# Node stages of a graph network on one Trainium2 core: operands stacked to 128 rows, two layers multiplied into one, biases on GpSimd

### Which function is being tuned?

```python
h = silu(concat(edge, x[src], x[dst]) @ W1_msg + b1_msg)
mean = segment_sum(h @ W2_msg + b2_msg, dst) / (1e-6 + count)
x = layernorm(x + silu(concat(x, mean) @ W1_upd + b1_upd) @ W2_upd + b2_upd)

source = segment_sum(concat(x[i], stf), i) / max(cnt, 1)     # every node also has an edge to itself
near = relu(segment_sum(concat(x[j], ef, et) @ W1.T + b1, i))
x = layernorm(x + concat(near, source) @ W2.T + b2)
```

### Which lines change?

In the first node stage the summed messages are divided by their count first, and the message's second layer is multiplied into the update's first (`w_in`, made once on the chip). `x` and the scaled sum stand side by side in `stack`, so that one transposition of 128 columns and one product over 128 rows take the place of two of each. `y` and `z` (the own-node part of the output, stored instead of `x1`) come from one product of 128 columns. The bias terms are made by GpSimd. ScalarE writes `y` into `src_y`, which replaces its zeroing and the addition of `y_tab`. In the second node stage two pairs of operands are stacked likewise, the product with `x1` is gone, and GpSimd adds three terms. GpSimd adds the time unit and the own edge to `src_sum` at the start of `sum_neighbours`. Most of the added lines, and few of those removed:

```diff
+        z_dram = nc.dram_tensor("z_dram", (NB * P, D), F32, kind="Internal").ap()
...
+        stacks = sb("stacks", [P, 2, D])
         src_y = sb("src_y", [P, NB, D])
...
+UPDATE_STEPS = ("cnt", "rcnt", "frac", "scale", "in_t", "in_c", "upd1", "pre", "silu", "hu_t", "hu_c", "upd2", "res",
+                "ln_sum", "ln_mean", "ln_cen", "ln_sq", "ln_var", "ln_eps", "ln_sqrt", "ln_rec", "ln_out",
+                "x1_t", "x1_c", "yz", "z", "y", "y_1", "y_rest", "y_2", "y_3")
+FINISH_STEPS = ("n13", "n2", "cnt", "cmax", "rcnt", "n2m", "n13_t", "n13_c", "emb", "sum", "relu",
+                "rn_t", "rn_c", "out", "res",
+                "ln_sum", "ln_mean", "ln_cen", "ln_sq", "ln_var", "ln_eps", "ln_sqrt", "ln_rec", "ln_out")
 
...
+        last = pe.transpose(h.bank[1 + half][:, at * P:(at + 1) * P], src[:, k, :, :].rearrange("p m d -> p (m d)"),
+                            ident[:, :])
+    return last
+
+
+def multiply_wide(pe, h, weight):
+
+    for k in range(KB):
+        last = pe.matmul(h.bank[0][:, k * D:(k + 1) * D], h.wide[:, k * P:(k + 1) * P], weight, start=True, stop=True)
+    return last
+
+
+def copy_wide(dve, h):
+
+    for half, (k0, kn) in enumerate(HALVES):
+        last = dve.tensor_copy(h.wide[:, k0 * P:(k0 + kn) * P], h.bank[1 + half][:, 0:kn * P])
+    return last
 
 
 def layernorm_first(dve, h, q):
@@ -1236,24 +1255,40 @@
...
 
 
-def layernorm_second(dve, h, q, per_store):
+def layernorm_second(dve, h, q, stored):
...
             def phase(e, f, g):
                 if f and e + 2 < GROUPS_N:
+                    f.turns.wait_after(sp, e // 2, "scale")
+                    load(f, e + 2)
                     f.turns.wait_after(sp, e // 2, "res")
-                    load(f, e + 2)
+                    sp.dma_start(f.stack[:, :, 0, :], node_rows(x_rows, e + 2)).then_inc(x_loaded[f.z], 16)
                 if g:
+                    g.turns.wait_after(sp, (e - 1) // 2, "z")
+                    sp.dma_start(node_rows(z_dram, e - 1), g.zrow[:, :, :]).then_inc(g.stored, 16)
                     g.turns.wait_all(sp, (e - 1) // 2)
...
+                    sp.dma_start(node_rows(y_dram, e - 1),
+                                 table[:, group_blocks(e - 1), :, :].rearrange("p k a d -> p k (a d)")).then_inc(g.stored, 16)
...
+            sp.dma_start(w_twice[0:D, :], columns(W2M)).then_inc(weights, 16)
+            sp.dma_start(w_twice[D:P, :], columns(W2M)).then_inc(weights, 16)
+            sp.dma_start(w_mean[:, :], columns(U1B)).then_inc(weights, 16)
+            for h in chains:
                 load(h, h.z)
-            sp.dma_start(w[:, :], wts).then_inc(weights, 16)
-            sp.dma_start(bb[:, :, :].rearrange("p a d -> p (a d)"), bias.to_broadcast([P, 7 * D])).then_inc(weights, 16)
+            sp.dma_start(w_yz[:, 0:D], columns(V1A)).then_inc(weights, 16)
+            sp.dma_start(w_yz[:, D:2 * D], columns(Z2B)).then_inc(weights, 16)
...
+            for half, (n13, rn) in enumerate(((V1B, Z2A), (V1C, Z2C))):
+                pool.dma_start(stacks[half * D:(half + 1) * D, 0, :], columns(n13)).then_inc(stacked, 16)
+                pool.dma_start(stacks[half * D:(half + 1) * D, 1, :], columns(rn)).then_inc(stacked, 16)
...
+                    if e == 0:
+                        pool.wait_ge(w_done, 2)
+                        pool.wait_ge(biases, 16)
+                    f.turns.wait_after(pool, p, "frac")
+                    pool.tensor_tensor(f.pre_bias[:, :, :], b2_in[:, :, :].to_broadcast([P, KB, D]),
+                                       f.frac[:, :].unsqueeze(2).to_broadcast([P, KB, D]), ALU.mult).then_inc(f.side, 1)
+                    pool.tensor_tensor(f.x_bias[:, :, :], f.stack[:, :, 0, :], broad(B2U), ALU.add).then_inc(f.side, 1)
+                    pool.wait_ge(f.side, p * 4 + 1)
+                    pool.sem_inc(f.turns.passed, 1)
+                    pool.tensor_tensor(f.pre_bias[:, :, :], f.pre_bias[:, :, :], broad(B1U), ALU.add).then_inc(f.side, 1)
+                if g:
+                    g.turns.wait_after(pool, q, "ln_out")
+                    pool.tensor_tensor(g.z_bias[:, :, :], g.res[:, :, :], broad(C2), ALU.add).then_inc(g.side, 1)
+
+            phases(chains, phase)
+            pool.wait_ge(stacked, 4 * 16)
+            pool.sem_inc(chains[0].turns.passed, 1)
+
+        @block.tensor
+        def _(pe):
+            pe.wait_ge(weights, 7 * 16)
+            pe.wait_ge(biases, 16)
+            pe.transpose(bank[0][0:D, 0:P], w_twice[:, :], ident[:, :])
+            pe.transpose(bank[0][0:D, P:2 * P], bb[:, B2M, :], ident[:, :]).then_inc(w_moved, 1)
+            pe.wait_ge(w_moved, 2)
+            pe.matmul(bank[1][:, 0:D], w_t[:, :], w_mean[:, :], start=True, stop=True)
+            pe.matmul(bank[1][:, D:2 * D], b2_t[:, :], w_mean[:, :], start=True, stop=True).then_inc(w_moved, 1)
+            pe.wait_ge(w_done, 2)
...
+                    f.turns.wait_before(pe, p, "in_t")
+                    transpose_pairs(pe, f, f.stack, ident).then_inc(f.turns.sem, 1)
...
+                    f.turns.wait_before(pe, p, "upd1")
+                    multiply_wide(pe, f, w_in[:, :]).then_inc(f.turns.sem, 1)
+                if g:
+                    g.turns.wait_before(pe, q, "yz")
+                    for k in range(KB):
+                        half, at = (0, k) if k < HALVES[1][0] else (1, k - HALVES[1][0])
+                        last = pe.matmul(g.bank[1 + half][:, at * P:(at + 1) * P], g.wide[0:D, k * P:(k + 1) * P],
+                                         w_yz[:, :], start=True, stop=True)
+                    last.then_inc(g.turns.sem, 1)
...
+                    multiply_blocks(pe, f.bank, [(f.wide[0:D, :], w_hu[:, :])]).then_inc(f.turns.sem, 1)
...
+                if g:
+                    g.turns.wait_before(act, q, "y")
+                    for half, (k0, kn) in enumerate(HALVES):
+                        last = act.activation(src_y[:, (e - 1) * KB + k0:(e - 1) * KB + k0 + kn, :],
+                                              g.pairs[half][:, :, 0, :], ACT.Copy)
+                    last.then_inc(g.turns.sem, 1)
...
+            dve.wait_ge(w_moved, 1)
+            dve.tensor_copy(w_t[:, :], bank[0][0:D, 0:P])
+            dve.tensor_copy(b2_t[:, :], bank[0][0:D, P:2 * P]).then_inc(w_moved, 1)
+            dve.wait_ge(w_moved, 3)
+            dve.tensor_copy(w_in[D:P, :], bank[1][D:P, 0:D]).then_inc(w_done, 1)
+            dve.tensor_copy(b2_in[:, 0, :], bank[1][:, D:2 * D]).then_inc(w_done, 1)
...
+                y = src_y[:, group_blocks(e - 1), :]
+                parts = [table[:, group_blocks(e - 1), a, :] for a in range(PARTS)]
+                if f:
+                    dve.wait_ge(f.loaded, p * 16 + 16)
+                    dve.wait_ge(x_loaded[f.z], p * 16 + 16)
+                    f.turns.wait_before(dve, p, "cnt")
+                    dve.tensor_scalar(f.sc[:, 0, :], f.acc[:, :, ACC_COUNT], 1e-6, None, ALU.add).then_inc(f.turns.sem, 1)
+                    f.turns.wait_before(dve, p, "rcnt")
...
+                    dve.tensor_tensor(f.frac[:, :], f.acc[:, :, ACC_COUNT], f.sc[:, 1, :], ALU.mult).then_inc(f.turns.sem, 1)
+                    f.turns.wait_before(dve, p, "scale")
+                    dve.tensor_tensor(f.stack[:, :, 1, :], f.acc[:, :, ACC_H:ACC_H + D], f.per_node(1), ALU.mult)\
+                        .then_inc(f.turns.sem, 1)
...
+                    f.turns.wait_before(dve, p, "in_c")
+                    copy_wide(dve, f).then_inc(f.turns.sem, 1)
...
+                    layernorm_second(dve, g, q, None)
+                    g.turns.wait_before(dve, q, "x1_c")
+                    copy_blocks(dve, g.bank, g.wide[0:D, :]).then_inc(g.turns.sem, 1)
...
+                    dve.wait_ge(f.side, p * 4 + 3)
+                    f.turns.wait_before(dve, p, "pre")
+                    dve.tensor_tensor(f.b[:, :, :], f.ps, f.pre_bias[:, :, :], ALU.add).then_inc(f.turns.sem, 1)
...
+                    dve.wait_ge(g.side, q * 4 + 4)
+                    dve.wait_ge(g.stored, q * 32 + 32)
+                    g.turns.wait_before(dve, q, "z")
+                    for half, (k0, kn) in enumerate(HALVES):
+                        last = dve.tensor_tensor(g.zrow[:, k0:k0 + kn, :], g.pairs[half][:, :, 1, :],
+                                                 g.z_bias[:, k0:k0 + kn, :], ALU.add)
+                    last.then_inc(g.turns.sem, 1)
...
+                    g.turns.wait_before(dve, q, "y_1")
+                    dve.tensor_copy(parts[0], y).then_inc(g.turns.sem, 1)
+                    g.turns.wait_before(dve, q, "y_rest")
+                    dve.tensor_tensor(g.a[:, :, :], y, parts[0], ALU.subtract).then_inc(g.turns.sem, 1)
+                    g.turns.wait_before(dve, q, "y_2")
+                    dve.tensor_copy(parts[1], g.a[:, :, :]).then_inc(g.turns.sem, 1)
+                    g.turns.wait_before(dve, q, "y_3")
+                    dve.tensor_tensor(parts[2], g.a[:, :, :], parts[1], ALU.subtract).then_inc(g.turns.sem, 1)
```

(204 more changed lines are left out.)

110 lines of the change are left out of this document (20 added, 90 removed).

### Where does the old version spend its time?

The page is one execution under the profiler, slowest core; times in us unless marked ns, Lnnn a source line. Parts: engine busy times, 40 slices in busy tenths (PEclk is TensorE's granted clock), DMA queues, the critical chain, the costliest instruction groups (busy, mean ns, idle before and its releaser), DMA issues. The chain is left out here.

```text
span 5211.5 us, 201927 instructions
## 1 busy us (share of the span) xinstructions
PE 4479.9 (86%) x82850; PEld 4400.4 (84%) x82850; DVE 3462.4 (66%) x5450; ACT 2720.8 (52%) x4612; POOL 1933.3 (37%) x1750
## 2 busy tenths in 40 slices
PE   3089999999999999999999999999956788898755
PEld 3089999999999999999999999999945788888754
DVE  4667676767676767676767767675434777777654
ACT  0156565656555656565656656565501566666500
POOL 0565555555554545454554545454000000000000
PEclk9999999999999999999999999999955899999855
DMA  9487777767776767776777777776311000000110
GB/s 394 155 269 240 234 239 235 240 223 240 228 230 218 236 220 235 225 235 221 236 228 222 236 220 239 225 236 212 94 41 29 16 9 10 9 9 10 24 39 18
DMA packets 466863, 896.23 MB, mean 172 GB/s; under 512 B 111431, under 2 KB 344129, under 8 KB 463601
## 3 DMA queue, kind: packets, MB, share of 16 engines
q1 hardware_dynamic: 372065, 602.89, 37.8%
q0 software_dynamic: 92752, 250.20, 14.1%
q10 hardware_dynamic: 1152, 29.90, 1.3%
HBM read 576.81 MB, written 306.04 MB: 169 GB/s over the span
## 5 line engine op out<-in xcount | busy, mean ns | idle before, releaser
L618 POOL DMA_INDIRECT dealt_dram<-dense,idx x1612 | 1819.7, 1129 | 1601.0 <-issue 1346.8
L674 ACT ACTIVATE tcopy<-bank 128x512 bf16<-128x512 bf16 x2600 | 1541.0, 597 | 1317.1 <-PE bank L798 1296.5
L752 PE MATMUL bank<-xin,oh 128*128 128x194 bf16 x7800 | 1146.9, 255 | 20.0 <-issue 16.9
L777 PE MATMUL bank<-xin,oh 128*128 128x194 bf16 x7644 | 1106.1, 253 | 0.3 <-issue 0.3
L726 PE MATMUL bank<-wa_parts,tcopy 128*128 128x64 bf16 x15600 | 891.9, 194 | 6.1 <-issue 5.9
L795 PE MATMUL bank<-ident_b,oh 128*128 128x128 bf16 x5200 | 753.8, 227 | 162.4 <-ACT tcopy L674 69.1
L917 DVE TENSOR_TENSOR oh<-keys,iota_slot 128x1280 bf16<-128x1280 bf16 x520 | 498.4, 958 | 567.8 <-PE bank L755 563.4
L1656 ACT ACTIVATE n_adj<-bank 128x512 bf16<-128x512 f32 x1040 | 594.2, 597 | 289.8 <-PE bank L1672 289.3
L777 PEld LDWEIGHTS bank<-xin,oh 128*128 128x128 bf16 x7644 | 680.3, 118 | 1.5 <-issue 0.4
L723 PE MATMUL bank<-xdw,tcopy 128*128 128x64 bf16 x7800 | 659.5, 194 | 5.5 <-issue 5.5
L752 PEld LDWEIGHTS bank<-xin,oh 128*128 128x128 bf16 x7800 | 643.8, 121 | 23.6 <-issue 19.5
(11 more groups left out here) (222 smaller groups left out, 8664.5 us busy)
## 6 DMA issues: line engine op xcount, KB each, us to landing
xin<-dealt_dram SPq DMA_DIRECT2D x520, 730.0 KB
dense<-edges SPq DMA_DIRECT2D x153, 768.0 KB
dense<-edges SPq DMA_DIRECT2D x51, 672.0 KB
dealt_dram<-src_sum ACTq DMA_DIRECT2D x8, 3650.0 KB, 59.3
dealt_dram<-dense,idx POOLq DMA_INDIRECT x1612
acc_dram<-dwin POOLq DMA_DIRECT2D x54, 130.0 KB
acc_dram<-src_sum SPq DMA_DIRECT2D x5, 1300.0 KB, 53.0
xdw<-xd_dram SPq DMA_DIRECT2D x52, 96.0 KB, 5.9
```

Source lines behind the costliest of these rows:

```text
L618: pool.indirect_dma_start(out=dealt[body % U], in_=dense[:, r, j, :], in_offset=None, out_offset=bass.IndirectOffsetOnAxis(ap=idx[:, body ...
L674: act.activation(tcopy[:, t % RT, :], tb[t % 2][:, 0:2 * P].bitcast(BF16), ACT.Copy)\
L752: pe.matmul(db[q][:, 0:W], rcv, edge_part(t, a), start=(b == 0 and a == 0), stop=(b == SELF and a == PARTS - 1), skip_group_check=True)
L777: last = pe.matmul(sbk[use % 2][:, b % 2 * W:(b % 2 + 1) * W], oh[:, c % RO, 0, :, k], edge_part(t, a), start=(q == 0 and a == 0), stop=(q ...
```

### How fast was the old version?

| What | Value |
|---|---|
| median time | 5200.41 us |
| the profiled execution: its time, its span | 5213.19 us, 5211.5 us |
| busy share of the span: TensorE, VectorE, ScalarE, GpSimd | 86%, 66%, 52%, 37% |
| first node stage, by the granted clock of 20 us stretches | about 3,790 to 4,060 us |
| neighbour sums | about 4,060 to 4,925 us |
| second node stage | about 4,925 to 5,211 us |

### What was predicted before the run?

The prediction took the chain of TensorE and VectorE taking turns to set both node stages' pace, with no engine full. It summed 63 + 122 - 5 - 5 = 175 us less, predicting 5025 us, range 4975 to 5080.

### Faster or slower?

Run time went down by 3.7%.

The changed kernel takes 5007.26 us (median of 4 runs, 5003.57 to 5024.71) against 5201.13 us before (5198.17 to 5202.99): a ratio of 0.9634, 95% interval 0.9612 to 0.9657, 194 us less.

What follows compares the result with a forecast made beforehand.

Steps and rivals of the forecast that it cites:

- the second stage: Second node stage: 16 to 17 us less a phase after part overlaps, or about 122 us less over the stage.
- the first stage: First node stage: 9 us less a phase from TensorE, VectorE and hand-overs, 63 us less over seven phases.
- the start of the neighbour sums: Start of the neighbour sums: GpSimd's additions to `src_sum` may delay them by up to 5 us.
- preparing the multiplied weights: Multiplying the message's second layer into the update's first on the chip: costs about 5 us once.
- 3.5 us for TensorE: First node stage, per phase: 63 TensorE instructions become 42 at 0.25 us, 5 us less, with 1.5 us back.
- 4 us for VectorE: First node stage, per phase: two 0.61 us copies and about five 0.62 us steps leave VectorE, together 4 us.
- 1.5 for hand-overs: First node stage, per phase: some eight hand-overs between engines at 0.2 us add 1.5 us to the saving.
- 70 TensorE instructions becoming 28: Second node stage, per phase: fewer TensorE instructions at 0.20 us each save 8.5 us.
- The term for VectorE: Second node stage, per phase: ten copies become four (3.7 us); about nine 0.62 us steps leave or shrink (5.5 us).
- The doubled width: First node stage, per phase: seven TensorE instructions twice as wide; 1.5 us of the 5 us saving comes back.
- its additions in the node stages: GpSimd's additions in both node stages: if 1 to 1.5 us each, they hide behind VectorE's layer norm and copies.
- the strongest way to a slower kernel: Both node stages wait for three chained GpSimd additions over 6 us each; other costs add 25 us: 5225 us; slower 0.03.

### Why was the prediction right, and where its sizes were off?

**The main cause.** The forecast was 5025 us, faster, because the node stages are a chain in which TensorE and VectorE take turns; 5007.26 us were measured, 194 us less than before. The main cause is TensorE work taken off that chain by stacking two operands to 128 rows and dropping products: with TensorE's old number of instructions put back into the changed kernel, and nothing else, it took 5123.46 us against 5010.66 us for the changed kernel beside it, 43.7 us more in the first node stage and 75.8 us in the second. VectorE's shorter work is the second cause: with 47.6 us of its time put back into the second stage that stage took 47.3 us longer (197.69 against 150.38 us). In the first stage VectorE's part was not tried. The mechanism was the forecast's, and what it had wrong are sizes: the second stage gave 18.8 us more than forecast and the first 5.2 more, while the start of the neighbour sums cost 2.0 more.

**The first stage: the right sum from two errors.** The prediction said 63 us less, minus 5 for preparing the multiplied weights; 63.2 us were measured with the preparation in it, whose own steps took 2.8 us (3811.99 to 3814.82 us). For each of seven phases it held 3.5 us for TensorE, from 63 instructions becoming 42, and the trace has 52.6/7 = 7.5: the 63 and 42 are calls in the source, while the trace's records fell from 688 to 449, 34 a phase. It held 4 us for VectorE and 1.5 for hand-overs, and VectorE's busy time fell only by 16.3/7 = 2.3 us; it would have been about 3.5 without two steps that grew by 1.24 us together beside GpSimd. The two errors cancelled: that the sum came out near is luck.

**The second stage: a mis-sized term.** The prediction said "at 99.4/490 = 0.20 us" that 70 TensorE instructions becoming 28 are 8.5 us less a phase, and 122 us for the stage; 140.8 us were measured. The term that was mis-sized is TensorE's, by its count: every product of fp32 operands is two instructions in the trace, so 105 became 42 in each group, 88.5 us less of TensorE in the stage, 12.6 us a phase. The price of 0.20 us was one of the trace's instructions, and it was multiplied by calls in the source; the 490 under it, over seven groups, are 70 for the products alone, without the 35 transpositions. The term for VectorE, about 9 us a phase (3.7 for copies and 5.5 for steps), is close to 58.5/7 = 8.4. For overlap the prediction took its 17.7 us a phase down to 16 to 17, and seven times that is 112 to 119 us, not the 122 it put into its sum. Its phase of about 34 us was 38.2 and 35.4 us in two phases of the trace; nothing in the sum hung on it. The discount was barely needed: the two engines' savings add up to 147.0 us, and 140.8 came.

**The doubled width: not paid.** In the first stage 1.5 us a phase were set aside for products of 128 columns; their instructions took 0.239 us against 0.230 for 64 columns, 0.13 us for the 14 of a phase.

**GpSimd: the waiting was right, the side effect was missed.** The prediction gave its additions in the node stages 1 to 1.5 us each and let them hide. They took 0.9 to 1.45 us, and in a middle phase of the second stage nothing waited for them. But two of VectorE's layer-norm steps in the first stage, which ran beside them, went from 0.62 to 1.26 and 1.22 us. With the biases made by VectorE in its waits for TensorE the two were back at 0.62 us and the kernel took 4997.57 us, 13 us less than the changed one (5010.66); the stages' traces account for 10.4 of it. So this part of the change cost time instead of saving it.

**The start of the neighbour sums.** Up to 5 us were allowed for GpSimd's additions to the sums; 7.0 us were lost, since VectorE's first instruction took 12.40 us beside an addition of 12.37 us. With the additions left out it took 0.23 us, and this place was 7.8 us shorter. The Trainium skill, "SBUF — State Buffer", section "SBUF: two separate sides", says that GpSimd and some VectorE instructions (those in a mode that uses two ports, or with two inputs in SBUF beside a GpSimd instruction that reads SBUF) need one shared pair of ports, and that whichever starts first holds it for the whole instruction while the other blocks. The trace agrees: GpSimd's addition began at 3998.42 us, VectorE's instruction 0.05 us later, and they ended within 0.1 us of each other. No run shows the mode of VectorE's instruction.

**The rival that did not come.** By the strongest way to a slower kernel, three chained GpSimd additions of over 6 us each would have kept the pace of both stages as it was; the longest in the node stages had a mean of 1.45 us.

### What carries over to other kernels?

Where two engines alternate on one chain, a microsecond taken from either can count nearly in full, although each is busy only about half of the stage (here 147.0 us of the two engines' work gave 140.8 us in the second stage); add the savings, and discount only what a timeline shows side by side. Count instructions from the trace's own count per group, not from the calls in the source. Before work is moved to GpSimd, look whether VectorE has waits that would hold it, and what VectorE does at the same time.

### What did the runs show of the hardware that was not expected?

- GpSimd stretched some of VectorE's instructions without any semaphore between them: from 0.62 to 1.26 us a 448-column step of two inputs, and from 0.23 to 12.40 us a 128-column one beside a 12.37 us addition. Not every one: a reduction (3857.17 us) inside a GpSimd addition of 1.38 us (3856.67 us) kept its 0.61 us, and in the second stage, where no addition ran beside them, the same two layer-norm steps kept 0.62 us.
- More TensorE work was cheaper than its count said: with TensorE's instructions put back, two phases of the second stage with 107 TensorE instructions each took 30.32 us at a granted clock of 0.56 and 26.15 us at 0.70; 42 product instructions took 9.06 us in the first and 4.80 us in the second. The changed kernel's second stage has 0.50, the lower level (1.2 GHz), in every stretch of 20 us from 4,880 to 5,020 us.
- A stationary operand filled to 128 rows, and a moving one widened from 64 to 128 columns, left an fp32 product instruction at 21.7/98 = 0.221 and 0.239 us, against 0.230 us for 64 rows and 64 columns, in a stage with a granted clock of 0.51.
